# Turning the hidden activations on VectorE, block by block, in an expert layer

## The edit

TensorE's four transposes of each half and ScalarE's copy out of PSUM are gone. VectorE, after the multiplication of a half, transposes `hid` in 32 x 32 blocks: one instruction for each pair of a quarter of the tokens and a quarter of the features, 16 in all, each working on 32 partitions and 4 blocks (128 elements a partition) and writing to the partitions of its feature quarter. The semaphore for "turned by TensorE" is gone, and the turn on VectorE waits for the down-projection that last read the same buffer.

```diff
--- before.py
+++ after.py
@@ -271,8 +271,7 @@
         s_gu = sem("gate_up_ready")
         s_silu = sem("silu_ready")
         s_hid = sem("hidden_ready")
-        s_ht = sem("hidden_turned")
-        s_htc = sem("hidden_copied")
+        s_htc = sem("hidden_turned")
         s_down = sem("down_ready")
         s_o = sem("tile_scaled")
         s_in = sem("tile_inputs_ready")
@@ -615,36 +614,23 @@
                     act.wait_ge(s_hid, n - 1)
                 nc.scalar.activation(act_g[:, q, :], bank[q][:, :], ACT.Silu).then_inc(s_silu, 1)
 
-            def copy_hidden(n, q):
-                act.wait_ge(s_ht, n + 1)
-                if not isinstance(n, int) or n >= 2:
-                    act.wait_ge(s_down, n)
-                nc.scalar.activation(hidT[:, q, :, :], bank[4 + q][:, :].rearrange("p (f j) -> p f j", f=4),
-                                     ACT.Copy).then_inc(s_htc, 1)
-
             act.wait_ge(s_table, 1)
             used = act.value_load(ends_i[0:1, NE - 1:NE], min_val=NE, max_val=NT)
 
             def tile(t, p):
                 with act.If(t < used):
                     silu(2 * t + 1, 1)
-                    copy_hidden(2 * t, 0)
                     with act.If(t + 1 < used):
                         silu(2 * t + 2, 0)
-                    copy_hidden(2 * t + 1, 1)
 
             silu(0, 0)
             silu(1, 1)
-            copy_hidden(0, 0)
             silu(2, 0)
-            copy_hidden(1, 1)
             with act.Fori(0, (NT - 2) // 2) as i:
                 tile(2 * i + 1, 1)
                 tile(2 * i + 2, 0)
             with act.If(used > NT - 1):
                 silu(2 * NT - 1, 1)
-                copy_hidden(2 * NT - 2, 0)
-                copy_hidden(2 * NT - 1, 1)
 
         @block.vector
         def _(dve):
@@ -1030,8 +1016,18 @@
             def hidden(n, q):
                 dve.wait_ge(s_silu, n + 1)
                 if not isinstance(n, int) or n >= 2:
-                    dve.wait_ge(s_ht, n - 1)
+                    dve.wait_ge(s_htc, n - 1)
                 nc.vector.tensor_tensor(hid[:, q, :], act_g[:, q, :], bank[2 + q][:, :], ALU.mult).then_inc(s_hid, 1)
+
+            def turn_hidden(n, q):
+                dve.wait_ge(s_hid, n + 1)
+                if not isinstance(n, int) or n >= 2:
+                    dve.wait_ge(s_down, n)
+                by_token = hid[:, q, :].rearrange("s (f p) -> s f p", f=4)
+                for a in range(0, 128, 32):
+                    for o in range(0, 128, 32):
+                        last = nc.vector.transpose(hidT[o:o + 32, q, :, a:a + 32], by_token[a:a + 32, :, o:o + 32])
+                last.then_inc(s_htc, 1)
 
             def scale(t, p):
                 dve.wait_ge(s_down, 2 * t + 3)
@@ -1044,23 +1040,30 @@
             inputs(0, 0)
             hidden(0, 0)
             inputs(1, 1)
+            turn_hidden(0, 0)
             hidden(1, 1)
+            turn_hidden(1, 1)
             hidden(2, 0)
+            turn_hidden(2, 0)
 
             def whole_tile(t, p):
                 inputs(t + 1, 1 - p)
                 hidden(2 * t + 1, 1)
+                turn_hidden(2 * t + 1, 1)
                 scale(t - 1, 1 - p)
                 hidden(2 * t + 2, 0)
+                turn_hidden(2 * t + 2, 0)
 
             def tile(t, p):
                 with dve.If(t < used):
                     with dve.If(t + 1 < used):
                         inputs(t + 1, 1 - p)
                     hidden(2 * t + 1, 1)
+                    turn_hidden(2 * t + 1, 1)
                     scale(t - 1, 1 - p)
                     with dve.If(t + 1 < used):
                         hidden(2 * t + 2, 0)
+                        turn_hidden(2 * t + 2, 0)
                 with dve.Else():
                     with dve.If(t - 1 < used):
                         scale(t - 1, 1 - p)
@@ -1073,6 +1076,7 @@
                 tile(2 * i + 2, 0)
             with dve.If(used > NT - 1):
                 hidden(2 * NT - 1, 1)
+                turn_hidden(2 * NT - 1, 1)
                 scale(NT - 2, 0)
                 scale(NT - 1, 1)
             with dve.Else():
@@ -1278,15 +1282,6 @@
                 pe.wait_ge(s_in, t + 1)
                 gate_up(2 * t, 0, p, at)
 
-            def turn_hidden(n, q):
-                pe.wait_ge(s_hid, n + 1)
-                if not isinstance(n, int) or n >= 2:
-                    pe.wait_ge(s_htc, n - 1)
-                for f in range(4):
-                    last = nc.tensor.transpose(bank[4 + q][:, f * ST:(f + 1) * ST], hid[:, q, f * 128:(f + 1) * 128],
-                                               ident[:, :])
-                last.then_inc(s_ht, 1)
-
             def down(n, q, t, p, at):
                 pe.wait_ge(s_htc, n + 1)
                 if q == 0 and (not isinstance(t, int) or t >= 1):
@@ -1306,11 +1301,9 @@
                     gate_up(2 * t + 1, 1, p, here)
                     with pe.If(t + 1 < used):
                         turn_in(t + 1, 1 - p, loads)
-                    turn_hidden(2 * t, 0)
                     down(2 * t - 1, 1, t - 1, 1 - p, place_of(t - 1))
                     with pe.If(t + 1 < used):
                         first_half(t + 1, 1 - p)
-                    turn_hidden(2 * t + 1, 1)
                     down(2 * t, 0, t, p, here)
                 with pe.Else():
                     with pe.If(t - 1 < used):
@@ -1322,9 +1315,7 @@
             here = place_of(0)
             gate_up(1, 1, 0, here)
             turn_in(1, 1, 1)
-            turn_hidden(0, 0)
             first_half(1, 1)
-            turn_hidden(1, 1)
             down(0, 0, 0, 0, here)
             with pe.Fori(0, (NT - 2) // 2) as i:
                 tile(2 * i + 1, 1, i + 2)
@@ -1332,9 +1323,7 @@
             with pe.If(used > NT - 1):
                 here = place_of(NT - 1)
                 gate_up(2 * NT - 1, 1, 1, here)
-                turn_hidden(2 * NT - 2, 0)
                 down(2 * NT - 3, 1, NT - 2, 0, place_of(NT - 2))
-                turn_hidden(2 * NT - 1, 1)
                 down(2 * NT - 2, 0, NT - 1, 1, here)
                 down(2 * NT - 1, 1, NT - 1, 1, here)
             with pe.Else():
```

## What the kernel has to compute

```python
t = _layer_norm(h, ln2_g, ln2_b).reshape(-1, H)          # H = 256
logits = jnp.einsum('th,eh->te', t, gate_w)               # 8 experts, each token takes 2
top_vals, top_idx = jax.lax.top_k(logits, TOP_K)
rw = jax.nn.softmax(top_vals, axis=-1)
...
for e in range(NUM_EXPERTS):
    g = jnp.einsum('th,ih->ti', t, gate_proj[e])          # 1024 hidden features
    u = jnp.einsum('th,ih->ti', t, up_proj[e])
    oe = jnp.einsum('ti,hi->th', jax.nn.silu(g) * u, down_proj[e])
    out = out + comb[:, e:e + 1] * oe
return h + out.reshape(B, S, H)
```

## The kernel as it stood

| what | value |
|---|---|
| median of three runs | 386.59 us |
| the profiled execution's own time | 386.44 us |
| its span in the trace | 384.7 us |
| TensorE matmuls, busy | 263.4 us (68%) |
| VectorE busy | 175.6 us (46%) |
| ScalarE busy | 106.9 us (28%) |
| TensorE busy from 230 to 370 us | 140.0 of 140 us, granted clock 1.00 |
| VectorE busy from 230 to 370 us | 29.9 of 140 us |
| ScalarE busy from 230 to 370 us | 27.7 of 140 us |
| one scaling of a tile's output on VectorE (L1040) | 483 ns |

### Its profile

The page is one execution under the profiler, slowest core; times in us unless marked ns, Lnnn a source line. Parts: engine busy times, 40 slices in busy tenths (PEclk is TensorE's granted clock), DMA queues, the critical chain, the costliest instruction groups (busy, mean ns, idle before and its releaser), DMA issues.

```text
span 384.7 us, 4945 instructions
## 1 busy us (share of the span) xinstructions
PE 263.4 (68%) x1074; PEld 171.8 (45%) x1075; DVE 175.6 (46%) x885; ACT 106.9 (28%) x370; POOL 55.0 (14%) x71
## 2 busy tenths in 40 slices
PE   6794000000007796844699999999999999999991
PEld 2583000000006584633446566566566566656661
DVE  3653599999999687438322122122122122112210
ACT  1564000006878416740112122122112212212210
POOL 8000000000000002200300122211122221211111
PEclk9699555555556999855699999999999999999998
DMA  7813999980000000031100115871915501182102
GB/s 184 222 32 100 120 302 294 423 374 8 0 2 0 0 2 1 1 112 61 41 7 9 27 29 181 273 269 20 346 31 201 180 14 26 14 300 68 14 2 26
DMA packets 21391, 41.48 MB, mean 108 GB/s; under 512 B 9225, under 2 KB 16745, under 8 KB 17841
## 3 DMA queue, kind: packets, MB, share of 16 engines
q1 hardware_dynamic: 14558, 35.74, 27.4%
q0 software_dynamic: 3072, 4.20, 6.4%
q10 hardware_dynamic: 3744, 1.36, 2.2%
HBM read 36.38 MB, written 4.91 MB: 107 GB/s over the span
## 4 chain that ended last, share of the span: by engine, by line
PE 36%; DVE 24%; issue 20%; DMA 10%; ACT 4%; POOL 4%; SPq 1%; POOLq 0%; ACTq 0%; DVEq 0%
PE bank L1270 15%; PE bank L1296 6%; DMA out<-big,target 5%; DVE reach L840 5%; DVE cost L777 4%; PE bank L1109 3%; PE bank L1171 3%; POOL out L459 2%; PE bank L1144 2%; DVE below L822 2%; DMA big<-distance_rows 2%; DMA shared<-ctx_t 2%; DVE cost L770 2%; DVE best L771 2%; PE bank L1286 2%
## 5 line engine op out<-in xcount | busy, mean ns | idle before, releaser
L1270 PE MATMUL bank<-weights,big 128*128 x256 | 116.9, 600 | 1.5 <-DVE big L1026 1.0
L1144 PE MATMUL bank<-attn_w,ident 128*128 128x256 f32 x58 | 17.8, 472 | 87.2 <-DVE reach L840 85.3
L1270 PEld LDWEIGHTS bank<-weights,big 128*128 128x128 f32 x256 | 49.2, 193 | 51.2 <-issue 49.7
L1296 PE MATMUL bank<-weights,big 128*128 x256 | 60.7, 380 | 0.7 <-DVE big L1040 0.5
L616 ACT ACTIVATE cost<-bank 128x512 f32<-128x512 f32 x32 | 19.1, 597 | 146.3 <-PE bank L1270 146.3
L1144 PEld LDWEIGHTS bank<-attn_w,ident 128*128 128x128 f32 x58 | 13.7, 242 | 89.9 <-issue 87.5
L1034 DVE TENSOR_TENSOR cost<-cost,bank 128x512 f32<-128x512 f32 x32 | 21.8, 682 | 63.9 <-ACT cost L616 63.9
L1296 PEld LDWEIGHTS bank<-weights,big 128*128 128x128 f32 x256 | 46.1, 190 | 6.2 <-issue 1.3
L1026 DVE TENSOR_SCALAR big<-bank,ln_w 128x128 f32<-128x128 f32 x32 | 11.7, 406 | 69.0 <-PE bank L1259 69.0
L441 POOL DMA_INDIRECT cost<-normed_rows,fetch x16 | 16.4, 1022 | 118.3 <-PE bank L1259 85.6
L459 POOL DMA_INDIRECT out<-big,target x16 | 25.3, 1583 | 55.4 <-DVE big L1040 55.4
(11 more groups left out here) (211 smaller groups left out, 308.0 us busy)
## 6 DMA issues: line engine op xcount, KB each, us to landing
weights<-gate_proj SPq DMA_DIRECT2D x8, 1024.0 KB, 4.9
weights<-up_proj SPq DMA_DIRECT2D x8, 1024.0 KB, 7.7
weights<-down_proj SPq DMA_DIRECT2D x8, 1024.0 KB, 10.0
shared<-ctx_t SPq DMA_DIRECT2D x8, 300.0 KB, 7.5
ctxn<-ctx_n SPq DMA_DIRECT2D x2, 1024.0 KB, 11.5
distance_rows<-turned SPq DMA_DIRECT2D x6, 143.8 KB
ctxn<-ctx_n SPq DMA_DIRECT2D x1, 840.0 KB, 17.3
xs<-x SPq DMA_DIRECT2D x1, 800.0 KB
```

Source lines behind the costliest of these rows:

```text
L1144: nc.tensor.matmul(bank[3][:, 0:256], ident[:, :], attn_w[:, 0, :], start=True, stop=True)
L1270: last = nc.tensor.matmul(bank[2 * k + q][:, :], tT[:, p, c, :], wflat[:, bass.ds(at + nc_o, 512)], start=(c == 0), stop=(c == HC - 1))
L1296: last = nc.tensor.matmul(bank[6][:, 0:H], hidT[:, q, f, :], wflat[:, bass.ds(at + o, H)], start=(q == 0 and f == 0), stop=(q == 1 and f = ...
```

## On the chip

Slower: a run takes 17.1% more time than it did.

The changed kernel takes 452.51 us (median of four runs, 449.53 to 455.4) against 386.42 us for the kernel before. The ratio is 1.1709, with a 95% interval of 1.1628 to 1.1789. The forecast was 391.5 us in a range of 381 to 401; the direction held, the size did not. The profiled execution, the longest of the four, took 455.4 us, with a span of 453.6 us.

What follows compares the result with a forecast made beforehand. TensorE was taken to set the expert stage's time, then chained by waits on VectorE's turn and scale. The sum 386.6 - 1 + 2 + 3 = 390.6 us, leaned a little higher, gave 391.5 us, range 381 to 401 us.

Steps and rivals of the forecast that it cites:

- TensorE's gain, 14 us if nothing else happened: Expert stage: without its four transposes a half (0.44 us), TensorE could save 32 x 0.44 = 14 us, leaving 10.53 us a tile.
- A turn of 3.4 us: VectorE, each half: 16 transposes of 128 elements, taken as 0.21 us each, so a turn T of about 3.4 us.
- The chain of waits: Expert stage: turn waits for the down-projection before it; in odd halves scale follows turn, next down-projection waits; 0.8 us a tile.
- the forecast of 2.5 us of kernel time for each 10 ns of a transpose: Whole kernel: each 10 ns more per VectorE transpose was said to be worth 2.5 us, hence leaning a little higher.
- 11.35: Expert stage: forecast time of a tile in us, 10.53 + 0.8, against 11.41 us before.
- T + 0.85: Odd halves: down-projection starts this long after gate/up started, 4.25 us with hand-overs, where 3.43 us would do.
- The two ends: Front: tile 2's inputs stand behind three turns, 2 us; end: last tile's down-projections wait for turn and scale, 3 us more.
- a saving of 1 us: Expert stage: a tile of 11.35 us in place of 11.41, over about 15 tiles, saves 1 us.

## Review

### Why the prediction missed the size

**The main cause.** The 16 instructions of a turn write in turn to four different partition quarters, and VectorE does not overlap such instructions. (A turn is the transposing of one half of a tile; a quarter is 32 partitions.) They follow each other by 0.316 us, and a turn takes 5.04 us. With the same 16 transposes writing to the quarter that they read, so that the quarter changed 4 times in a turn, the turn took 3.58 us and the kernel 405.7 us against 452.5: some 47 of the 66 us of loss, the clock that comes back with them included. With four transposes over all 128 partitions the turn took 0.89 us and the kernel 376.9 us, 11 us less than the kernel before. Both leave the blocks in the wrong quarters, so only their time counts. The mechanism is one that the Trainium skill describes ("VectorE: DVE Perf Modes", section "Two Vector instructions with no wait between them"): "A held instruction starts only when every earlier Vector instruction has finished", and an instruction is held when its source or its target begins in another quadrant than the last one's did; the page gives this as a model. By that rule all 16 transposes of the change are held, and no order of the two loops avoids it, as either the source's or the target's quarter changes each time. The measurements agree: held transposes start 0.013 us after the one before has ended, those not held about 0.07 us before it has (0.207 us apart and 0.280 us long over 128 partitions; with the quarter kept, one runs from 301.02 to 301.28 us and the next starts at 301.21). That a change of the source's quarter alone holds an instruction is not shown: in every run here it came with a change of the target's.

**TensorE's gain, 14 us if nothing else happened: right.** A tile without the turn on TensorE was to take 10.53 us; with the turn of 0.89 us on VectorE it took 10.54 us.

**A turn of 3.4 us (16 transposes, 0.21 us apart): the step that failed first.** It took 5.04 us, with 0.316 us between them. I took the distance of two transposes, 0.21 us, from six independent products of 160 elements. Those keep their quarter throughout, and so overlap; the 16 transposes don't. The one transpose in the kernel before lasted 204 ns for 32 elements. Two products in the kernel before, of 160 and 512 elements, lasted 314 and 682 ns, 1.05 ns an element; 96 elements more would make the transpose 304 ns, and 303 were measured: the length was there to be estimated, the overlap was not. For instructions that keep their quarter the assumption was about right: 0.207 us were measured for the transposes over 128 partitions.

**The chain of waits: right in form, too short, and the second step that failed.** The down-projection waiting for turn and scale, and the next turn for that down-projection, was the structure of the tile that was measured. With the scale ahead of the turn, and no other difference, a tile took 12.51 us and the kernel 413.8 us. But the forecast of 2.5 us of kernel time for each 10 ns of a transpose counted one of a tile's two turns. At 5.04 us both lie on the chain: VectorE's inputs and product stand behind the turn of the first half and are late as well. The undisturbed tile is 2 x 5.08 + 2.53 (inputs, products, scale) + 1.75 idle = 14.44 us, so 10 ns more cost 0.32 us a tile, 5 us in all. The slope as I had it would have given 26 us for the 106 ns that I was off. What came of it is 14.44 - 11.35 = 3.1 us a tile, 46 us over 15 tiles.

Even the shorter turns of 3.6 to 3.7 us were dearer than I had forecast. With plain copies in place of the transposes (same partitions and size, nothing turned) a turn T took 3.69 us and the kernel 406.5 us. The down-projection started 4.66 us after gate/up, T + 0.97 and not T + 0.85. The tile took 12.2 us on average, where my sum would give 10.53 + (T + 0.85 - 3.43) = 11.6: beside the 0.12 us of the hand-over, TensorE lost some 0.24 us a tile in starting again after a wait, and 0.37 us in every second tile between a down-projection and the next gate/up, where it waited for no other engine. No turn of 16 instructions that was tried came below the kernel before.

**TensorE's clock: left out.** TensorE stands idle 2.6 us ahead of one down-projection in two, and its granted clock is 0.85 to 0.96 over stretches of about 40 us of the stage, with single down-projections at 3.09 us in place of 1.99. With five matmuls of no use in that gap the clock was 1.00 from 240 to 400 us and the kernel took 444.2 us, so that costs about 8 us.

**The two ends: 2 us at the front and 3 us at the end foreseen, some 9 and 8 measured.** At the front TensorE waits 4.67 us for the inputs of the third tile, which stand behind three turns, and its next gate/up takes 5.95 us in place of 3.70. The last down-projections start 6.2 us after the one before in place of 1.0, by the longer turn, and run at a lower clock, 6.51 us in place of 4.10.

**The sum.** The 66 us are 49 us in the 13 tiles after the first ones, some 9 us before them and 8 us behind; I had put a saving of 1 us, 2 us and 3 us there.

### What to carry to other kernels

Before work moves to VectorE, count its instructions and ask of each pair in a row whether source and target stay in the same quarter of the partitions; if the target does not, the cost is the full length of each, not the distance seen between neighbours elsewhere in the profile (a source that changes alone was not tried). When an engine's new work stands ahead of a small operation for which the bottleneck waits, put the small one first: here that alone took the kernel from 452.5 to 413.8 us. And a price per instruction carries over into the sum only as long as the same legs of the chain are the longest; look again once a duration has passed the slack beside it.

### What the runs showed of the hardware

- Transposes of 128 float32 elements a partition last 0.303 us over 32 partitions with a change of quarter and follow each other by 0.316 us. Over 32 partitions with the quarter kept they last 0.26 us, and the next starts 0.07 us before one has ended. Over 128 partitions without a change they follow each other by 0.207 us, so an instruction that moves four times the data holds VectorE a third less time.
- A VectorE copy of the same shape lasts 0.219 us, and its neighbours come 0.231 us apart with a change of quarter.
- A float32 matmul of 256 columns appears as two records and holds TensorE for 0.43 us at full clock (10 of them 4.31 us, 303.57 to 307.88).
- With a gap of 2.6 us once in some 14 us TensorE's granted clock was 0.85 to 0.96 over stretches of about 40 us, and 1.00 with the gap filled.
